# Transformer block with mixture of experts: silu in place of tanh for batch 0, rotary swap by a VectorE shuffle for batches 1 to 3, and new orders of work

## What was changed

Six things are changed.

- Chunks of batch 0 (n below 10) take silu on ACT directly, written to `act`; their step `act` on DVE is gone, and the gates of batch 0 carry 1 and not 0.5.
- The weights of the two chosen experts and the shared gate come from tanh (sigmoid(z) = 0.5 + 0.5 tanh(z/2)), with two small ACT instructions and fewer DVE ones; the exp, add and reciprocal are gone.
- ACT's tables are loaded by hand: the set with silu at the very start, the set with exp ahead of the first `main`.
- For batches 1 to 3 the swapped product on PE (`rope.b.1`) is gone. A DVE `stream_shuffle` swaps the rows of the first product out of PSUM into `rope_s`, and POOL multiplies by sin (`sin`).
- x of batch 1 is loaded by itself ahead of the gate and up weights, and x of batches 2 and 3 after their second piece.
- The orders of all engines are new.

```diff
@@ -61,6 +61,12 @@
 HALVES = 2
 HALF_HEADS = H // HALVES
 
+SILU_BATCHES = 1
+SILUS = SILU_BATCHES * CHUNKS
+
+SWAPPED_ON_PE = (0,)
+SWAP = [i ^ H for i in range(32)]
+
 BLOCK = 32
 BLOCKS = P // BLOCK
 
...
 PE_ORDER = """
-warm.0 warm.1 warm.2 warm.3 xnT.0 vg.0 rope.0.0 rope.0.1 up.0 up.1 xnT.1 gates_b.0.3 gates_b.0.0 vg.1 rope.1.0
-rope.1.1 up.2 up.3 gates_b.0.1 up.4 xnT.2 up.5 gates_b.0.4 gates_b.0.2 vg.2 up.6 up.7 rope.2.0 rope.2.1 up.8
-up.9 scan.0.0 scan.0.1 down.0 up.10 scan.0.2 up.11 scan.0.3 down.1 scan.0.4 scan.0.5 down.2 scan.0.6 down.3
...
-down.31 main.3.13 down.32 main.3.14 up.36 wo.1 main.3.15 down.33 up.37 pv.3.1 outT.2 up.38 up.39 down.34 out.3
-down.35 down.36 down.37 outT.3 wo.2 down.38 down.39 wo.3
+warm.0 warm.1 warm.2 warm.3 xnT.0 vg.0 rope.0.0 rope.0.1 xnT.1 up.0 up.1 vg.1 rope.1.0 gates_b.0.3 gates_b.0.0
+up.2 gates_b.0.1 up.3 xnT.2 up.4 gates_b.0.4 gates_b.0.2 up.5 rope.2.0 up.6 up.7 scan.0.0 vg.2 scan.0.1 up.8
+scan.0.2 up.9 scan.0.3 scan.0.4 down.0 xnT.3 scan.0.5 down.1 scan.0.6 up.10 scan.0.7 scan.0.8 down.2 down.3
...
+down.29 wo.1 up.38 up.39 pv.3.1 outT.2 down.30 down.31 out.3 down.32 down.33 down.34 down.35 outT.3 wo.2 down.36
+down.37 down.38 wo.3 down.39
 """
 ACT_ORDER = """
-pad.0.1 moment.0 xn.0 xnT.0 vg.0 round.0 pad.0.0 gap_exp.0 moment.1 tanh.0 round.1 xn.1 tanh.1 xnT.1 parts.0.1
-gates_b.0.3 round.2 parts.0.3 gates_b.0.0 vg.1 round.4 moment.2 tanh.2 round.3 tanh.3 xn.2 gates_b.0.1 tanh.4
-gap_exp.1 xnT.2 tanh.5 gates_b.0.4 parts.1.1 tanh.6 parts.1.3 tanh.7 moment.3 gates_b.0.2 vg.2 tanh.8 tanh.9
...
-heads_t.3.0 tanh.37 heads_t.3.1 tanh.38 outT.2 tanh.39 outT.3
+pad.0.1 pad.0.0 moment.0 xn.0 xnT.0 vg.0 moment.1 round.0 gap_tanh.0 xn.1 round.1 parts.0.1 xnT.1 parts.0.3
+moment.2 vg.1 tanh.0 round.2 gates_b.0.3 xn.2 gates_b.0.0 tanh.1 round.3 tanh.2 gates_b.0.1 parts.1.1 tanh.3
+xnT.2 tanh.4 gap_tanh.1 parts.1.3 round.4 tanh.5 moment.3 gates_b.0.4 tanh.6 gates_b.0.2 tanh.7 vg.2 tanh.8 xn.3
...
+tanh.38 tanh.39 heads_t.3.1 outT.2 outT.3
 """
 DVE_ORDER = """
-norm.0.0 norm.0.1 gating.0.0 gating.0.1 split.0 norm.1.0 norm.1.1 gating.0.2 gating.0.3 rope.0.0 gating.0.4
-gating.0.5 rope.0.1 gating.0.6 parts.0.0 norm.2.0 act.0 hidden_u.0 parts.0.2 act.1 norm.2.1 parts.0.4 hidden_u.1
-gating.1.0 gating.1.1 rope.1.0 act.2 hidden_u.2 act.3 hidden_u.3 rope.1.1 gating.1.2 act.4 hidden_u.4 norm.3.0
-norm.3.1 act.5 gating.1.3 hidden_u.5 gating.1.4 gating.1.5 act.6 gating.1.6 hidden_u.6 act.7 hidden_u.7 rope.2.0
...
-wo.1 act.37 hidden_u.36 hidden_u.37 act.38 hidden_u.38 act.39 out.3 hidden_u.39 wo.2 y.3 wo.3
+norm.0.0 norm.0.1 norm.1.0 norm.1.1 gating.0.0 rope.0.0 gating.0.1 gating.0.2 rope.0.1 gating.0.3 parts.0.0
+split.0 gating.0.4 parts.0.2 norm.2.0 norm.2.1 gating.0.5 parts.0.4 gating.0.6 rope.1.0 gating.1.0 hidden_u.0
+gating.1.1 gating.1.2 norm.3.0 gating.1.3 hidden_u.1 hidden_u.2 norm.3.1 hidden_u.3 gating.1.4 hidden_u.4
+gating.1.5 hidden_u.5 rope.2.0 gating.1.6 hidden_u.6 hidden_u.7 scan.0.0 scan.0.1 scan.0.2 hidden_u.8 scan.0.3
...
+wo.2 wo.3 y.3
 """
 POOL_ORDER = """
-pad.2.0 pad.1.0 rstd.0 pad.1.1 xnT_low.0 rstd.1 xnT_low.1 split.1 split.2 rstd.2 split.3 split.4 parts.1.0
-xnT_low.2 parts.1.2 parts.1.4 rstd.3 gated.0 gated.1 gated.2 gated.3 gated.4 parts.2.0 gated.5 gated.6 parts.2.2
-parts.2.4 xnT_low.3 gated.7 pad.2.1 gated.8 gated.9 gated.10 gated.11 parts.3.0 gated.12 parts.3.2 gated.13
...
+pad.1.0 rstd.0 xnT_low.0 rstd.1 pad.1.1 xnT_low.1 rstd.2 split.1 sin.1 split.2 parts.1.0 split.3 parts.1.2
+xnT_low.2 parts.1.4 gated.0 split.4 gated.1 gated.2 rstd.3 gated.3 sin.2 parts.2.0 gated.4 gated.5 xnT_low.3
+parts.2.2 parts.2.4 gated.6 gated.7 pad.2.0 gated.8 sin.3 gated.9 parts.3.0 pad.2.1 gated.10 gated.11 parts.3.2
...
 """
...
@@ -211,8 +217,12 @@
 GATES_AT = {b: i for i, b in enumerate(TURNED)}
 
 
+ACT_STEPS = steps(ACT_ORDER)
+assert ACT_STEPS.index(("tanh", SILUS - 1)) < ACT_STEPS.index(("main", 0, 0)), "Silu and Exp are in two table sets"
+
+
 def steps_of_act():
-    return steps(ACT_ORDER)
+    return ACT_STEPS
 
 
 def steps_of_dve():
...
@@ -367,7 +377,9 @@
         def split_parts(eng, ops, b, i):
 
             if i == 0:
-                eng.wait_ge(v_free, after_v("rope", b, 2))
+                eng.wait_ge(v_free, after_v("rope", b, 2 if b in SWAPPED_ON_PE else 1))
+                if b not in SWAPPED_ON_PE:
+                    eng.wait_ge(sin_done, b)
                 if b > 0:
                     eng.wait_ge(parts_done, b)
                 ops.tensor_tensor(qk[:, :, :], rope_c[:, :, :], rope_s[:, :, :], ALU.add).then_inc(qk_done, 1)
@@ -400,7 +412,7 @@
             ops.tensor_tensor(low, const[:, at:at + WGU_COLS], high.bitcast(F32), ALU.subtract).then_inc(wgu_split[i], 1)
 
         def wait_x(eng, b):
-            eng.wait_ge(x_rest_loaded if b else x_first_loaded, 16)
+            eng.wait_ge((x_first_loaded, x_second_loaded)[b] if b < 2 else x_rest_loaded, 16)
 
         block = ctx.enter_context(nc.Block())
 
@@ -588,6 +600,7 @@
                 act_e.wait_ge(a_filled, A_INDEX[step] + 1)
                 return a_bank[A_INDEX[step] % 2]
 
+            nc.scalar.preload_act_table_set("silu_and_others")
             act_e.wait_ge(warm_zeros_set, 1)
 
             for name, *index in steps_of_act():
@@ -619,10 +632,14 @@
 
                         act_e.wait_ge(gates_done, b)
                     act_fn(logits[:, :, :], src[:, :, D:D + GATES], ACT.Copy).then_inc(a_free, 1)
-                elif name == "gap_exp":
-                    (b,) = index
-                    act_e.wait_ge(gap_done, 2 * (b + 1))
-                    act_fn(gap_exp[:, :, :], gap[:, :, :], ACT.Exp).then_inc(gap_exp_done, 1)
+                elif name == "gap_tanh":
+                    (b,) = index
+                    act_e.wait_ge(gap_done, b + 1)
+                    if b > 0:
+
+                        act_e.wait_ge(pair_w_done, 2 * b)
+                    act_fn(gap_tanh[:, :, 0:1], gap[:, :, :], ACT.Tanh, scale=0.5)
+                    act_fn(gap_tanh[:, :, 1:2], logits[:, :, E:E + 1], ACT.Tanh, scale=0.5).then_inc(gap_tanh_done, 1)
                 elif name == "gates_b":
                     b, i = index
                     src = filled("gates_b", b, i)
@@ -675,8 +692,11 @@
                 elif name == "main":
 
                     b, s = index
+                    n = H * b + s
+                    if n == 0:
+
+                        nc.scalar.preload_act_table_set("exp_and_others")
                     src = filled("main", b, s)
-                    n = H * b + s
                     if n >= PB:
 
                         act_e.wait_ge(pv_done, (n - PB) // OCT + 1)
@@ -699,9 +719,16 @@
                 elif name == "tanh":
                     (n,) = index
                     act_e.wait_ge(gu_filled, n + 1)
-                    if n > 1:
-                        act_e.wait_ge(act_done, n - 1)
-                    act_fn(tanh[:, n % 2, :], gu_bank[n % 2][:, 0:S], ACT.Tanh, scale=0.5).then_inc(tanh_done, 1)
+                    gate = gu_bank[n % 2][:, 0:S]
+                    if n < SILUS:
+
+                        if n > 1:
+                            act_e.wait_ge(hidden_u_done, n - 1)
+                        act_fn(act[:, n % 2, :], gate, ACT.Silu).then_inc(tanh_done, 1)
+                    else:
+                        if n - 2 >= SILUS:
+                            act_e.wait_ge(act_done, n - 2 - SILUS + 1)
+                        act_fn(tanh[:, n % 2, :], gate, ACT.Tanh, scale=0.5).then_inc(tanh_done, 1)
 
         @block.vector
         def _(dve):
@@ -745,40 +772,38 @@
                     dve.wait_ge(top_done, T * (b + 1))
                     for t in range(T):
                         v.max_index(top_at[:, t, :], top[:, t, :], logits[:, t, 0:E]).then_inc(top_at_done, 1)
-                    v.tensor_tensor(gap[:, :, 0], top[:, :, 1], top[:, :, 0], ALU.subtract).then_inc(gap_done, 1)
-                    v.tensor_scalar(gap[:, :, 1], logits[:, :, E], -1.0, None, ALU.mult).then_inc(gap_done, 1)
+                    if b > 0:
+                        dve.wait_ge(gap_tanh_done, b)
+                    v.tensor_tensor(gap[:, :, :], top[:, :, 0:1], top[:, :, 1:2], ALU.subtract).then_inc(gap_done, 1)
                 elif i == 2:
                     dve.wait_ge(top_at_done, T * (b + 1))
-                    v.tensor_copy(top_atf[:, :, :], top_at[:, :, 0:2]).then_inc(gap_step, 1)
+                    v.tensor_copy(top_atf[:, :, :], top_at[:, :, 0:2]).then_inc(top_atf_done, 1)
                 elif i == 3:
-                    dve.wait_ge(gap_exp_done, b + 1)
-                    dve.wait_ge(gap_step, 5 * b + 1)
-                    v.tensor_scalar(gap_one[:, :, :], gap_exp[:, :, :], 1.0, None, ALU.add).then_inc(gap_step, 1)
-
+                    dve.wait_ge(top_atf_done, b + 1)
                     v.tensor_tensor(picked[:, :, :, :], c("iota").unsqueeze(1).unsqueeze(1).to_broadcast([P, T, 2, E]),
```

(85 more changed lines are left out.)

43 lines of the change are left out of this document (18 added, 25 removed).

## The program it belongs to

```python
xn = layernorm(x)                                  # x: 32 batches x 256 tokens x 128
q, k, v = xn @ wq.T, xn @ wk.T, xn @ wv.T          # 16 heads of 8
q, k = rope(q), rope(k)                            # (a, b) -> (a c - b s, a s + b c) on neighbours
attn = softmax(q @ k.T / sqrt(8)) @ v @ wo.T
gates = softmax(xn @ Wg.T); scores, inds = top_k(gates, 2); scores /= sum(scores)
h = silu(xn @ We_gate.T) * (xn @ We_up.T)          # 16 experts, 64 wide each
y = sum over the two chosen experts of (h @ We_down.T) * score
shared = (silu(xn @ Ws_gate.T) * (xn @ Ws_up.T)) @ Ws_down.T        # 256 wide
out = x + attn + y + sigmoid(xn @ Wsg.T) * shared
```

## The kernel as it stood

| what | before |
|---|---|
| median of 3 runs | 128.55 us (127.53 to 129.17) |
| the profiled execution, its own time | 127.17 us |
| its span, slowest core (all cores 124.8 to 125.6) | 125.6 us |
| PE busy | 117.2 us (93%) |
| DVE busy | 97.5 us (78%) |
| ACT busy | 77.8 us (62%) |
| POOL busy | 57.8 us (46%) |
| granted TensorE clock | 1.000 on every core |

### Its profile

The page is one execution under the profiler, slowest core; times in us unless marked ns, Lnnn a source line. Parts: engine busy times, 40 slices in busy tenths (PEclk is TensorE's granted clock), DMA queues, the critical chain, the costliest instruction groups (busy, mean ns, idle before and its releaser), DMA issues.

```text
span 125.6 us, 3275 instructions; the slowest of 8 cores (124.8 to 125.6 us)
## 1 busy us (share of the span) xinstructions
PE 117.2 (93%) x1136; PEld 98.4 (78%) x1136; DVE 97.5 (78%) x281; ACT 77.8 (62%) x193; POOL 57.8 (46%) x73
## 2 busy tenths in 40 slices
PE   6948599999999999999999999999999999999990
PEld 4738499998779995989598799859599778697990
DVE  6258999999999999999998988969896703318351
ACT  7549898772572774487796265857577545684410
POOL 6971298969979500027497000000089306402430
PEclk9999999999999999999999999999999999999999
DMA  4899504444464185910004270068203931000002
GB/s 67 142 257 341 222 8 125 133 120 130 112 142 122 41 203 144 226 30 9 0 1 127 70 186 10 3 149 176 61 10 89 214 73 50 0 0 32 18 0 83
DMA packets 7676, 12.34 MB, mean 98 GB/s; under 512 B 1644, under 2 KB 5868, under 8 KB 6892
## 3 DMA queue, kind: packets, MB, share of 16 engines
q1 hardware_dynamic: 7404, 12.10, 38.2%
q10 hardware_dynamic: 256, 0.03, 0.2%
HBM read 9.91 MB, written 2.15 MB: 96 GB/s over the span
## 4 chain that ended last, share of the span: by engine, by line
PE 74%; DVE 8%; DMA 7%; issue 3%; ACT 3%; SPq 1%; POOL 1%; ACTq 0%; DVEq 0%
PE gu_bank L427 17%; PE pv_bank L523 12%; PE y_bank L579 11%; PE a_bank L488 11%; PE v_bank L498 10%; DMA const<-consts 5%; PE a_bank L477 4%; DVE neg_max L835 3%; DMA rows<-shift 3%; PE v_bank L427 2%; PE a_bank L465 2%; DVE act L849 1%; DVE hidden L857 1%; PE v_bank L552 1%; PE v_bank L535 1%
## 5 line engine op out<-in xcount | busy, mean ns | idle before, releaser
L934 POOL TENSOR_TENSOR hidden<-hidden,gates_b 128x256 f32<-128x256 f32 x40 | 28.3, 735 | 52.0 <-DMA gates_b<-gates_dram 41.5
L683 ACT ACTIVATE probs<-a_bank 128x512 f32<-128x512 f32 x64 | 37.1, 597 | 20.0 <-PE a_bank L488 16.7
L835 DVE TENSOR_REDUCE neg_max<-v_bank 128x2 f32<-128x512 f32 x64 | 42.3, 681 | 4.4 <-PE v_bank L498 4.3
L427 PE MATMUL gu_bank<-xnT_high,weights_high 128*128 128x256 f32 x80 | 25.3, 316 | 0.3 <-DVE weights_low L400 0.3
L579 PE MATMUL y_bank<-const,hidden 128*128 128x128 f32 x160 | 23.8, 275 | 0.0
L498 PE MATMUL v_bank<-rows 123*128 123x256 bf16 x128 | 23.2, 274 | 0.2 <-DVE neg_max L835 0.2
L849 DVE SCALAR_TENSOR_TENSOR act<-tanh,gu_bank 128x256 f32<-128x256 f32 x40 | 16.3, 410 | 9.0 <-ACT tanh L704 8.9
L488 PE MATMUL a_bank<-rows 125*128 125x256 bf16 x128 | 22.6, 273 | 0.3 <-DMA rows<-shift 0.3
L427 PE MATMUL gu_bank<-xnT_low,weights_high 128*128 128x256 f32 x80 | 22.6, 282 | 0.0
L427 PE MATMUL gu_bank<-xnT_high,weights_low 128*128 128x256 f32 x80 | 22.5, 281 | 0.0
L704 ACT ACTIVATE tanh<-gu_bank 128x256 f32<-128x256 f32 x40 | 15.2, 383 | 10.3 <-PE gu_bank L427 10.0
(11 more groups left out here) (85 smaller groups left out, 151.8 us busy)
## 6 DMA issues: line engine op xcount, KB each, us to landing
gates_b<-gates_dram SPq DMA_DIRECT2D x6, 576.0 KB, 7.3
const<-consts SPq DMA_DIRECT2D x6, 256.0 KB, 8.4
parts_dram<-parts SPq DMA_DIRECT2D x4, 384.0 KB, 3.3
rows<-parts_dram SPq DMA_DIRECT2D x8, 192.0 KB
rows<-parts_dram SPq DMA_DIRECT2D x4, 256.0 KB
...
```

What stands on the lines that cost most here:

```text
L427: last = mm(dst, w[i], x_parts[j], start=(n == 0), stop=(n == len(PASSES) - 1))
L683: act_fn(probs[:, n % PB, :, :], src[:, :].rearrange("p (t s) -> p t s", t=T), ACT.Exp, scale=SCALE).then_inc(a_free, 1)
L835: v.tensor_reduce(neg_max[:, half, at, :], src[:, :].rearrange("p (t k) -> p t k", t=T), AX_X, ALU.max, negate=True).then_inc(v_free, 1)
L934: g.tensor_tensor(at, at, gates_b[b % DEPTH][:, min(ch, PAIRS), :], ALU.mult).then_inc(hidden_done, 1)
```

## A guess before measuring

The prediction took PE to bound the kernel from about 37 to 122 us and DVE between 26 and 37 us. Its sum was 128.55 - 2.1 - 1.0 - 0.4 + 0.3 = 125.3 us, range 123.0 to 127.7.

## On the chip

Run time went up by 1.1%.

| what | before | after |
|---|---|---|
| median | 128.69 us (127.16 to 129.3, 21 runs) | 129.7 us (128.48 to 130.98, 21 runs) |
| ratio, with its 95% interval | | 1.0108 (1.0076 to 1.0141) |
| the profiled execution | 127.17 us | 129.75 us |
| spans of its cores | 124.8 to 125.6 us | 123.9 to 127.8 us |
| granted TensorE clock, mean of a core | 1.000 on all | 0.957 to 0.987 on seven cores, 0.996 on core 0 |

The change made the kernel 1.1% slower where 2.5% faster was forecast.

The account below looks back on a forecast made before the run.

Parts of the forecast that it names:

- Three rope products less, 2.1 us: On PE: three swapped rope products gone, each six matmuls and 0.71 us of the chain; 2.1 us off, two after 37 us.
- DVE's stall between 26 and 37 us, 1.0 us: Chain on DVE there, hiding up to 1.3 us of PE stall; silu takes 4.1 us off DVE, winning 1.0 us.
- One addition hidden at the end, 0.4 us: At the end, `wo.3` ahead of the last `down` hides one of two last additions behind PE; 0.4 us off.
- New stalls, 0.3 us: Later first exponentials, more POOL work ahead of weight splits, and `up.0` near 13.4 us, not 11.1: 0.3 us added.
- mostly traded for another wait: At the start, the 1.38 us PE waited for xn of batch 1 is mostly replaced by another wait.
- The base of the sum, 128.55 us: Time of the kernel before, 128.55 us, from which the prediction subtracted its gains.
- The way to the other side: POOL and DVE behind before 30 us, batch 0 `up` chunks 3 to 4 us later, end 129.5 us; no separate chance.
- The second table load, 1.28 us on ACT: 1.28 us on ACT, which has slack where it stands, but it delays the first exponentials.
- 3.5 us of gain: The prediction's sum for the rest of the change, 128.7 - 3.5, with the start's idle time put back.

## Looking back

### Why the prediction failed

The prediction took off 2.1 us for three rope products, 1.0 us of hidden stall and 0.4 us at the end, added 0.3 us for new stalls, and came to 125.3 us. Measured were 129.7 us against 128.69 us, ratio 1.0108 (1.0076 to 1.0141).

**The main cause of the slower time is TensorE's clock.** The new orders leave PE idle three times in its first 15 us (2.06, 1.53 and 1.23 us on core 6), and on most cores the granted clock then falls from 2.4 to 1.2 GHz for 3 to 10 us, just when `up`, `vg` and `rope` of the start are to run. The same 12 products of `up` took 2.90 us on such a core and 1.66 us on one that kept its clock. Cores that kept it have a median span of 124.1 us, those at a mean of 0.99 126.7 us, those at 0.96 127.5 us; before it was 125.7 us. Two runs show the cause from both sides. With 24 products of zeros in the idle stretches, and no step of the computation earlier, 73 of 80 cores kept the clock and the kernel took 128.01 us, ratio 0.9952 (0.9907 to 0.9997). And the kernel before, with only one pad and one weight split moved so that its start is late, lost the clock on all cores and took 135.29 us, though nothing else of the change is in it; a part of that is the late start itself.

The clock is not the whole of the miss: the filler brought back 1.7 us of the 4.4 us between forecast and time. And the kernel before takes 127.95 us (median) in those runs in which none of its own cores loses clock, no more than the 128.01 us with the filler. So with the clock kept on both sides the change won nothing that can be seen, where 3.2 us had been forecast.

The Trainium skill, in TensorE: Matmul & The Clock Gate, section "What's actually happening", puts it so: "the default state is throttled, and activity releases the throttle". The run with the filler agrees: with products of zeros as the only activity added, 73 of 80 cores kept the clock, where 30 of 128 did without. The same page, section "Wait — 56ns, not 53.3ns?", has the start-to-start time of matmuls as columns over 1.2 GHz in the low state, and columns over 2.4 GHz plus about 2.5 ns in the high one; an estimate from it for 256 columns is 213 and 109 ns. The trace agrees on the low state (15.60, 15.81, 16.02 us on core 6, 0.21 us apart). In the high one it has 0.12 us (14.94, 15.05, 15.17 us on core 0), a little more than the estimate, and the measurement decides.

Step by step:

- *Three rope products less, 2.1 us*: right. 18 matmuls at 0.12 us are gone from PE.
- *DVE's stall between 26 and 37 us, 1.0 us*: right and a little small. A core at full clock issues 95 matmuls there and the kernel before 84; 11 more at 0.115 us are 1.3 us. Counted to the end of the kernel it comes to 1.5 us: from the point where the second transpose and the first two `up` chunks are both done (14.61 us on core 1 before, 16.40 us on core 0 after) to the end of the last product PE needs 108.0 us before and 104.4 us after, 3.6 us less, of which the rope products are 2.1 us and stalls the other 1.5 us.
- *One addition hidden at the end, 0.4 us*: wrong, it gave nothing. The old order had one of the two additions hidden already, behind the last `wo.3`; the new one hides the other behind the last `down`. The last product and the last addition of core 1 before, then of core 0 after:

```profile
122.02 0.61 PE L552 MATMUL v_bank<-const,out_t 128*128 128x128 f32 x4
122.75 0.42 DVE L891 TENSOR_TENSOR xin<-v_bank,xin 128x256 f32<-128x256 f32 x1
```

```profile
120.20 0.61 PE L591 MATMUL y_bank<-const,hidden 128*128 128x128 f32 x4
120.93 0.42 DVE L899 TENSOR_TENSOR xin<-y_bank,xin 128x256 f32<-128x256 f32 x1
```

From the end of the product to the end of the addition it is 0.54 us in both.

- *New stalls, 0.3 us*: this is the step that failed, twice. First, its size. The set of steps named above is done 1.8 us later at full clock (16.40 against 14.61 us; the cores of the kernel before lie between 14.2 and 14.9 us), so the new stalls at the start are about 1.8 us and not 0.3 us. The prediction put `up.0` at 13.4 us, from the moved weight split; measured are 14.73 to 15.29 us over the eight cores. It overlooked that `pad.0.0` now stands ahead of the variance of batch 0 on ACT, which runs at 5.64 us and not 3.97 us, with all of batch 0 behind it: with this pad alone put back `up.0` came at 13.02 to 14.23 us. And it overlooked that POOL now fills a part of `rows` beside DVE's rope steps: a 128x4 copy on DVE took 1.05 to 1.24 us and ended with the fill, where it took 0.13 us before, and DVE's product with sin took 1.17 us and not 0.68 us (core 0), which makes the weight split about 0.5 us later; this is read from the traces, and no run tests it. Second, the prediction had no term for the clock, which costs the other cores 2.6 to 3.4 us more by the medians above. It said of the idle time that it was "mostly traded for another wait". It is, in microseconds; but the stretches of the kernel before (0.65, 0.97, 0.27, 0.33 and 1.38 us on core 1) left the clock at 1.00, and those of the kernel after did not.
- *The base of the sum, 128.55 us*: it holds a loss of clock of its own. The profile that the prediction read, with clock 1.000 on every core, is of an execution of 127.17 us; over 25 runs the kernel before takes 127.95 us where every core keeps its clock (11 runs) and 128.94 us where one or more do not (14 runs).
- *The way to the other side*, POOL and DVE behind before 30 us and 129.5 us: the time is near, the mechanism is in the main another. `up.0` did come 3.6 to 4.2 us later than the 11.12 us of core 1 before, and DVE has a share in it. But at full clock little of that is left: PE idles only 0.15 us between 15 and 37 us (core 0), and the span is 123.9 us. The 129.7 us come from the cores whose clock fell. The last link did hold: the 3.6 us by which a slowed core is behind at the first scan are 3.9 us at the end.
- *The second table load, 1.28 us on ACT*: it stands at 41.81 us on core 6 and the chain of waits stays on PE across it. It costs nothing that can be seen.

What stays open: putting the pad or the weight split and `up.0` back, or both, gave ratios of 1.0006, 0.995 and 0.9954, so none of them reached the 3.5 us of gain. With the split and `up.0` back `up.0` started 2.9 us earlier and full-clock cores still had 124.4 us, because 2.4 us came back as idle time of PE, 1.64 us of it ahead of `vg.1`, which waits for a copy on ACT that stands behind a step waiting for DVE. Whether another order of ACT frees this was not run; moving the variance of batch 2 behind two weight splits on POOL made it worse (130.56 us). Which cores lose their clock is open too. Also, the time less the span of the slowest core is 1.83 us with the change and 1.53 us before, by the medians, and so for every variant with silu and two table loads (1.80 to 1.88 us) against every one without (1.52 to 1.55 us); no run tells which of its parts adds these 0.3 us.
